# Degree counts in 11-column one-hots, one gather a list, and the inverse root at the end of the first layer

**Trace summary.** The page is one execution under the profiler, slowest core; times in us unless marked ns, Lnnn a source line. Parts: engine busy times, 40 slices in busy tenths (PEclk is TensorE's granted clock), DMA queues, the critical chain, the costliest instruction groups (busy, mean ns, idle before and its releaser), DMA issues. The chain is left out here.

```text
span 3901.7 us, 102065 instructions
## 1 busy us (share of the span) xinstructions
PE 3613.5 (93%) x24664; PEld 3245.9 (83%) x24764; DVE 3366.3 (86%) x9995; ACT 3082.4 (79%) x7263; POOL 2253.9 (58%) x2520
## 2 busy tenths in 40 slices
PE   2699999999999899999999999997999987888888
PEld 2699999999999788888888888886888886887887
DVE  6899999999999588888888888886888886888888
ACT  0688888888888699999999999996777775666666
POOL 6555555555555344444444444444777776777776
PEclk9999999999999999999999999998999998999999
DMA  1455555554555477877877777775777776999998
GB/s 31 126 164 166 164 162 166 165 162 162 167 165 162 162 249 251 250 246 250 249 250 249 251 251 247 250 250 165 233 225 226 227 224 200 301 302 299 302 302 285
DMA packets 389430, 844.55 MB, mean 216 GB/s; under 512 B 69499, under 2 KB 70912, under 8 KB 389346
## 3 DMA queue, kind: packets, MB, share of 16 engines
q1 hardware_dynamic: 310664, 667.95, 49.6%
q0 software_dynamic: 76448, 174.95, 18.4%
q10 hardware_dynamic: 2266, 1.06, 0.1%
HBM read 535.57 MB, written 308.51 MB: 216 GB/s over the span
## 5 line engine op out<-in xcount | busy, mean ns | idle before, releaser
L1498 POOL DMA_INDIRECT c_gat<-g_rows,c_ix x882 | 921.6, 1045 | 339.5 <-issue 221.2
L1253 POOL DMA_INDIRECT b_gat<-h,b_ix x588 | 608.7, 1035 | 273.7 <-POOL b_ix L1250 150.6
L1019 POOL DMA_INDIRECT a_xg<-in_x_dram,a_ix x588 | 591.0, 1005 | 274.5 <-POOL a_ix L1016 150.7
L48 PE MATMUL a_psB<-w_hi,a_at_lo 128*128 128x256 f32 x1568 | 514.1, 328 | 0.3 <-DVE a_at_lo L1080 0.3
L1599 PE MATMUL c_psT<-c_hot,c_gat_lo 128*128 128x480 f32 (+13 forms) x1470 | 488.5, 342 | 0.0
L1599 PE MATMUL c_psT<-c_hot,c_gat_hi 128*128 128x480 f32 (+13 forms) x1470 | 451.0, 327 | 0.0
L49 PE MATMUL a_psB<-w_lo,a_at_hi 128*128 128x256 f32 x1568 | 441.2, 281 | 0.0
L50 PE MATMUL a_psB<-w_hi,a_at_hi 128*128 128x256 f32 x1568 | 440.9, 281 | 0.0
L1608 PE MATMUL c_psZ<-wg,c_sums 128*128 128x128 f32 x3136 | 428.0, 280 | 0.9 <-ACT c_zs L1564 0.9
L1512 DVE TENSOR_SCALAR c_hot<-iota,key_c 128x480 fp32r<-128x480 f16 (+7 forms) x882 | 402.2, 503 | 12.5 <-PEq L757 12.5
L1588 PE MATMUL c_psT<-ident,c_own 128*128 128x128 f32 x1568 | 255.1, 286 | 163.1 <-DVE c_gat_lo L1517 149.7
(11 more groups left out here) (183 smaller groups left out, 10927.4 us busy)
## 6 DMA issues: line engine op xcount, KB each, us to landing
h<-a_hout SPq DMA_DIRECT2D x196, 512.0 KB, 3.1
b_own<-h SPq DMA_DIRECT2D x196, 512.0 KB
c_own<-g_rows SPq DMA_DIRECT2D x392, 256.0 KB
x<-b_xs SPq DMA_DIRECT2D x196, 256.0 KB, 2.0
g_rows<-b_hn SPq DMA_DIRECT2D x196, 256.0 KB, 3.6
g_rows<-c_res SPq DMA_DIRECT2D x196, 256.0 KB
c_xs<-x SPq DMA_DIRECT2D x196, 256.0 KB
a_xg<-in_x_dram SPq DMA_DIRECT2D x195, 256.0 KB, 3.4
```

The costliest lines, as they stand in the source:

```text
L48: nc.tensor.matmul(acc, lo, moving_hi, start=start, stop=False)
L1019: pool.indirect_dma_start(xg[:, r, T + w, :], None, x, bass.IndirectOffsetOnAxis(ap=ix[:, r, w:w + 1], axis=0)).then_inc(gath_loaded[r], 16)
L1253: pool.indirect_dma_start(gat[:, r, w, :], None, h1, bass.IndirectOffsetOnAxis(ap=ix[:, r, w:w + 1], axis=0)).then_inc(gath_loaded[r], 16)
L1498: pool.indirect_dma_start(gat[:, r, w, :], None, g, bass.IndirectOffsetOnAxis(ap=ix[:, r, w:w + 1], axis=0)).then_inc(gath_loaded[r], 16)
```

**Starting point.**

- median of 3 runs: 3907.21 us (3899.39 to 3909.68)
- the profiled execution: 3904.54 us, its span 3901.7 us
- busy share: PE 93%, DVE 86%, ACT 79%, POOL 58%
- granted TensorE clock: 0.989 of full speed
- start of `gin_first` (first a_ instruction): 109.41 us
- start of `gin_second` (first b_ instruction): 1309.89 us

**Computes.**

```python
h = relu(layernorm(x))
# L0: two GIN convolutions
agg = segment_sum(h[src], dst);  h1 = relu(relu((h + agg) @ W1a + b1a) @ W1b + b1b)
agg = segment_sum(h1[src], dst); x1 = x + (relu((h1 + agg) @ W2a + b2a) @ W2b + b2b)
# L1: two GCN layers, each edge list with a loop at every node
deg = segment_sum(1, dst) + 1;   r = rsqrt(deg)
h = relu(layernorm(x1))
for W, b in ((W1, b1), (W2, b2)):
    h = relu(segment_sum((h @ W)[src] * (r[src] * r[dst])[:, None], dst) + b)
out = x1 + h
```

**Modification.** There are three parts. The high one-hot holds 11 columns instead of 32: all three windows use the same iota, the product of window w goes to PSUM partitions 32w to 32w + 31 without accumulation, and the spreading matrix has 96 rows, which add the windows. The convolutions' edges (9 pieces for each of 49 groups, a piece of 128 list entries following the last) come by one gather of 1152 entries a list instead of nine of 128. The four VectorE instructions of the inverse root leave `prepare` and `count_pass` and stand behind VectorE's pipeline in `gin_first`; the square root on ScalarE stays.

```diff
+    HI = WP[0] * T // 16
-        spread_at = sb("spread_at", [32, 4, P])          # spread, counts likewise
+        spread_at = sb("spread_at", [32 * W, 4, P])
# GpSimd
-                made(pool.iota(iota_hi[:, :, :], pattern=[[-WP[0] * T // 16, W], [1, 32]], ...
+                made(pool.iota(iota_hi[:, :, :], pattern=[[0, W], [1, HI]], ...
+                made(pool.memset(hot_hi[:, :, :, :], 0.0))
...
-                    for k in range(9):
-                        pool.indirect_dma_start(run_c[:, kind, k, :], None, lists[kind],
-                                                bass.IndirectOffsetOnAxis(ap=start_c[0:GB, k:k + 1], axis=0)
+                    pool.indirect_dma_start(run_c[:, kind, :], None, lists[kind],
+                                            bass.IndirectOffsetOnAxis(ap=start_c[0:GB, 0:1], axis=0)
# TensorE
-                        ins = nc.tensor.matmul(bank[k][0:32, at:at + 16], hot_hi[:, u, j, :], hot_lo[:, u, j, :],
-                                               start=w == 0, stop=w == W - 1)
+                        ins = nc.tensor.matmul(bank[k][32 * w:32 * w + 32, at:at + 16], hot_hi[:, u, j, :],
+                                               hot_lo[:, u, j, :], start=True, stop=True)
# VectorE
-                nc.vector.tensor_scalar(spread[:, :, :], spread_at[:, :, :], 0.0, None, ALU.is_equal).then_inc(d, 1)
+                for w in range(W):
+                    rows = slice(32 * w, 32 * w + 32)
+                    ins = nc.vector.tensor_scalar(spread[rows, :, :], spread_at[rows, :, :], float(W0[w] - 4 * 32 * w), None,
+                                                  ALU.is_equal)
...
-                        hot_hi[:, u, :, :].rearrange("p (s w) a -> p s w a", w=W),
-                        hi_i[:, at].rearrange("p (s w) -> p s w", w=W).unsqueeze(3).to_broadcast([P, CT, W, 32]),
-                        iota_hi[:, :, :].unsqueeze(1).to_broadcast([P, CT, W, 32]), ALU.is_equal).then_inc(hot_ready, 1)
+                        hot_hi[:, u, :, 0:HI], wide(hi_i[:, at], HI),
+                        iota_hi[:, 0, :].unsqueeze(1).to_broadcast([P, CT * W, HI]), ALU.is_equal).then_inc(hot_ready, 1)
...
-                dve.wait_ge(run_c_in, 16 * 18)
+                dve.wait_ge(run_c_in, 16 * 2)
...
-                dve.wait_ge(root_ready, 1)
-                inverse_root(nc, dve, c, deg, sqdeg, rs0, d, 9 + NB + 9)
# gin_first, VectorE
                 run_pipeline(dve, sh, step, -4, S, K)
+                inverse_root(nc, dve, c, c["deg"], c["sqdeg"], rs0, root_step, 0)
```

More of the change, by code:

```diff
@@ L179, in graph_kernel @@
             "rsdeg": sb("rsdeg", [P, sh.S * T]),
+            "deg": sb("deg", [P, sh.S * T]),
+            "sqdeg": sb("sqdeg", [P, sh.S * T]),
             "sp_passed": ctx.enter_context(nc.semaphore("sp_passed")),
@@ L231, in prepare @@
         base_c = sb("base_c", [GB, 9])
-        later = sb("later", [SB, 9])
         row = sb("row", [SB, G + 1])
@@ L238, in prepare @@
         start_i = sb("start_i", [SB, G], I32)
-        starts = sb("starts", [SB, 1])
-        start_c = sb("start_c", [SB, 9], I32)
-        run_c = sb("run_c", [GB, 2, 9, P], I32)
+        start_c = sb("start_c", [SB, 1], I32)
+        run_c = sb("run_c", [GB, 2, 9 * P], I32)
         srcs_c = sb("srcs_c", [GB, 9, P])
@@ L257, in prepare @@
         lo_i = sb("lo_i", [P, S * W], I32)
-        iota_hi = sb("iota_hi", [P, W, 32], BF16)
+        iota_hi = sb("iota_hi", [P, W, HI], BF16)
         iota_lo = sb("iota_lo", [P, 16], BF16)
@@ L261, in prepare @@
         hot_lo = sb("hot_lo", [P, 2, CT * W, 16], BF16)
-        spread_at = sb("spread_at", [32, 4, P])
[L263 to L267, removed]
+        spread_at = sb("spread_at", [32 * W, 4, P])
+        spread = sb("spread", [32 * W, 4, P], BF16)
+        counts = sb("counts", [32 * W, S, 16], BF16)
         pad_src = sb("pad_src", [1, sh.PAD], I32)
@@ L313, in _ @@
                                allow_small_or_imprecise_dtypes=True))
-                made(pool.iota(iota_hi[:, :, :], pattern=[[-WP[0] * T // 16, W], [1, 32]], base=0, channel_multiplier=0,
+                made(pool.iota(iota_hi[:, :, :], pattern=[[0, W], [1, HI]], base=0, channel_multiplier=0,
                                allow_small_or_imprecise_dtypes=True))
+                made(pool.memset(hot_hi[:, :, :, :], 0.0))
                 made(pool.iota(iota_lo[:, :], pattern=[[1, 16]], base=0, channel_multiplier=0,
@@ L323, in _ @@
                                    allow_small_or_imprecise_dtypes=True))
-                made(pool.iota(later[:, :], pattern=[[P, 9]], base=0, channel_multiplier=0,
-                               allow_small_or_imprecise_dtypes=True))
                 pool.wait_ge(consts, n_consts[0])
@@ L341, in _ @@
                 for kind in (1, 0):
-                    for k in range(9):
-                        pool.indirect_dma_start(run_c[:, kind, k, :], None, lists[kind],
-                                                bass.IndirectOffsetOnAxis(ap=start_c[0:GB, k:k + 1], axis=0)
-                                                ).then_inc(run_c_in, 16)
+                    pool.indirect_dma_start(run_c[:, kind, :], None, lists[kind],
+                                            bass.IndirectOffsetOnAxis(ap=start_c[0:GB, 0:1], axis=0)
+                                            ).then_inc(run_c_in, 16)
             @block.sync
@@ L398, in _ @@
                     nc.scalar.activation(counts[:, lo:hi, :].rearrange("p s b -> p (s b)"),
-                                         bank[k][0:32, 0:(hi - lo) * 16], ACT.Copy).then_inc(bank_read, 1)
+                                         bank[k][0:32 * W, 0:(hi - lo) * 16], ACT.Copy).then_inc(bank_read, 1)
                 act.wait_ge(deg_ready, NB)
-                nc.scalar.activation(sqdeg[:, :], deg[:, :], ACT.Sqrt).then_inc(root_ready, 1)
+                nc.scalar.activation(c["sqdeg"][:, :], c["deg"][:, :], ACT.Sqrt).then_inc(root_ready, 1)
                 act.wait_ge(bias_in, 16)
@@ L485, in _ @@
                 dve.wait_ge(consts, n_consts[0])
-                nc.vector.tensor_scalar(spread[:, :, :], spread_at[:, :, :], 0.0, None, ALU.is_equal).then_inc(d, 1)
+                for w in range(W):
+                    rows = slice(32 * w, 32 * w + 32)
+                    ins = nc.vector.tensor_scalar(spread[rows, :, :], spread_at[rows, :, :], float(W0[w] - 4 * 32 * w), None,
+                                                  ALU.is_equal)
+                ins.then_inc(d, 1)
                 dve.wait_ge(near_in, 16 * (G + 1))
@@ L494, in _ @@
                                                op0=ALU.mult, op1=ALU.add).then_inc(start_ready, 1)
[L495 to L498, removed]
+                nc.vector.scalar_tensor_tensor(out=start_c[:, :], in0=row[:, G:G + 1], scalar=float(P),
+                                               in1=within[:, G:G + 1], op0=ALU.mult, op1=ALU.add).then_inc(start_ready, 1)
                 dve.wait_ge(w_split, 1)
@@ L546, in _ @@
                         iota_lo[:, :].unsqueeze(1).to_broadcast([P, CT * W, 16]), ALU.is_equal).then_inc(hot_ready, 1)
-                dve.wait_ge(run_c_in, 16 * 18)
-                nc.vector.tensor_tensor(keys_c[:, :, :], run_c[:, 1, :, :], wide(base_c[:, :], P), ALU.subtract).then_inc(chain_c, 1)
-                nc.vector.tensor_copy(srcs_c[:, :, :], run_c[:, 0, :, :]).then_inc(chain_c, 1)
-                dve.wait_ge(chain_c, 2)
+                dve.wait_ge(run_c_in, 16 * 2)
+                nc.vector.tensor_tensor(keys_c[:, :, :], run_c[:, 1, :].rearrange("p (k e) -> p k e", k=9), wide(base_c[:, :], P), ALU.subtract).then_inc(chain_c, 1)
+                nc.vector.tensor_copy(srcs_c[:, :, :], run_c[:, 0, :].rearrange("p (k e) -> p k e", k=9)).then_inc(chain_c, 1)
+                dve.wait_ge(chain_c, 1)
                 nc.vector.tensor_scalar(lo_c[:, :, :], keys_c[:, :, :], 0.0, None, ALU.is_ge).then_inc(chain_c, 1)
-                dve.wait_ge(chain_c, 4)
+                dve.wait_ge(chain_c, 3)
                 for k in range(9):
@@ L555, in _ @@
                                                    in1=lo_c[:, k, :], op0=ALU.is_lt, op1=ALU.mult).then_inc(chain_c, 1)
-                dve.wait_ge(chain_c, 13)
+                dve.wait_ge(chain_c, 12)
                 nc.vector.scalar_tensor_tensor(out=held_c[:, :, :], in0=keys_c[:, :, :], scalar=1.0, in1=in_c[:, :, :],
@@ L562, in _ @@
                     dve.wait_ge(spread_done, b + 1)
-                    nc.vector.tensor_scalar(deg[:, b * SB * T:(b + 1) * SB * T], bank[b][:, 0:SB * T], 1.0, None,
+                    nc.vector.tensor_scalar(c["deg"][:, b * SB * T:(b + 1) * SB * T], bank[b][:, 0:SB * T], 1.0, None,
                                             ALU.add).then_inc(deg_ready, 1)
@@ L629, in count_pass @@
         hot_c = sb("hot_c", [EP, 8, NCOL], BF16)
-        deg = sb("deg", [P, NCOL])
-        sqdeg = sb("sqdeg", [P, NCOL])
-        rs0 = sb("rs0", [P, NCOL])
```

(8 more changed lines are left out.)

**Outcome.** New time over old: 0.9941, so faster.

The changed kernel takes 3883.06 us (median of 5 runs, 3878.55 to 3890.95), the kernel before, on the same chip, 3907.08 us (5 runs, 3899.39 to 3909.68). The ratio is 0.9941 with a 95% interval of 0.9926 to 0.9957, that is 17 to 29 us less. The prediction was 3888 us.

The account below looks back on a forecast made before the run. VectorE was taken to set the pace of the first 105 of 3902 us; 11.7 + 8.05 - 1 = 18.8 us off 3907.2 gave 3888 us, range 3878 to 3897.

Parts of the forecast that it names:

- VectorE's comparisons, by their number of elements, bound the counting loop: Counting loop: cutting the wide comparison from 1344 to 462 elements takes it from 1.56 to about 0.63 us.
- A chunk takes 1.40 us: Counting loop: 14 chunks take 19.6 us instead of 31.3, a gain of 11.7 us.
- a risk, a batch of 2.2 us: Counting loop: matmuls into three PSUM quadrants take 2.2 us a chunk; with the root delaying layer two, about 3904 us.
- the forecast of the hand-over: Counting loop: VectorE's 1.30 us a chunk about equals TensorE's 1.29, so passing buffers shows, making 1.40 us.
- The 18 short gathers would have held up the shorter loop: List gathers: the last ends at 79.03 us, the shorter loop near 74; two gathers issued first remove the wait.
- The inverse root, moved out of the first stage to the end of the first layer: End of first stage: moving it gives 8.05 us; about 1 us is given back before the second layer.
- The larger memset on GpSimd: Ahead of the counting loop: it lies before GpSimd waits for VectorE and costs nothing.
- two more VectorE comparisons ahead of the loop: Spreading matrix set-up: they run before the first gathers land and cost nothing.
- the two large terms: First stage: 11.7 us from the counting loop and 8.05 us from the moved inverse root.

**Why the prediction was right, and where its steps missed.**

The changed kernel takes 3883.06 us against 3907.08 us, a ratio of 0.9941 (0.9926 to 0.9957). The direction and the size were right: 18.8 us less were forecast, to 3888 us. The main cause is that VectorE's work sets the length of the first stage, before any convolution, from the counting of the degrees on, and that 20.9 us of it went: 12.86 us in the counting loop and 8.06 us of the inverse root behind it. Of these, 2.72 us were lost again before the loop and 1.2 us at the end of the first layer. That leaves 17.0 us to be seen in the traces (18.2 us at the start of the first layer, less 1.2). The timed difference of 24.0 us has an interval of 17 to 29 us, which just reaches down to it. The 7 us between the two are not explained by any step that was traced. From the first layer's beginning on, the profiled kernels of this study take 3789.1 to 3802.4 us, and three kernels with one part of the change undone, timed together with the kernel before, were 2.6, 13.9 and 8.4 us faster than it where their traces give 4.0, 16.5 and 10.0. So the traced gains are borne out there, and scatter is enough for the 7 us, though it is not shown to be all of them.

- *VectorE's comparisons, by their number of elements, bound the counting loop.* Right, and it is most of the gain. A comparison of 462 elements instead of 1344 was put at 0.63 us and took 0.64. With the 32 columns put back and all else as changed, a chunk took 2.24 us again (14 chunks 31.34 us instead of 18.46), though its 42 matmuls stayed at 0.57 us, and the ratio to the kernel before was 0.9995 (0.9985 to 1.0004).

- *A chunk takes 1.40 us, since TensorE's 1.29 us of matmuls, as long as VectorE's work on a chunk, show in the hand-over of the buffers between the two.* This term was mis-sized: a chunk took 1.32 us, the loop gained 12.86 us and not 11.7. The prediction left the matmuls at 1.29 us and gave the three PSUM quadrants (groups of 32 partitions) no effect except as a risk, a batch of 2.2 us. They more than halved the batch of 42 matmuls, to 0.57 us, and TensorE fell out of the way. With all products sent to one quadrant again the batch took 1.30 us and a chunk 1.385 us, whether the three windows' products were added or not; the forecast of the hand-over was sound and the batch it stood on was not. The Trainium skill, in "TensorEngine Tiling (Array Packing)", section Key Properties, says that different tiles of the array can load weights and multiply in parallel; these traces are in line with it, 13.6 ns a matmul (0.57 us / 42) with three quadrants in turn against 31 ns with one.

- *The 18 short gathers would have held up the shorter loop.* Wrong, and without effect on the sum. The step took the end of the last gather, 79.03 us, as fixed. But beside the loop the gathers went one to a chunk at both lengths that ran: 2.23 us apart at 2.24 us a chunk, 1.32 apart at 1.32, which is near the 1.26 us that they take ahead of the loop. With nine gathers a list put back the last was issued at 71.27 us, VectorE did not wait, and the first layer began 0.5 us later, all of it from before the loop. In these traces the long gathers are worth half a microsecond at most.

- *The inverse root, moved out of the first stage to the end of the first layer, gives 8.05 us and about 1 us is lost there.* Right: 8.06 and 1.2 us. With the root put back the first layer began at 99.46 us instead of 91.21 and the idle stretch between the layers was 8.81 us instead of 2.03.

- *The larger memset on GpSimd and two more VectorE comparisons ahead of the loop cost nothing.* Wrong for the memset, which cost 2.7 us; right for the comparisons, behind which VectorE still idled 8.21 us for gathers. The step asked only whether GpSimd was needed meanwhile; nobody waited for the memset, but VectorE's comparison of 588 elements beside it, begun at 6.39 us in both kernels, went from 2.46 to 5.61 us, and the row index, the list gathers and the loop all follow from that comparison. With the memset moved to a time when VectorE waited for data the comparison took 2.47 us and the first layer began at 88.54 us instead of 91.21. The kernel before had a hint of it: there the same comparison takes 2.46 us the first time and 0.51 to 0.74 us the three times that it comes later, so some 2 us of delay stood there already. Other set-up work of GpSimd runs beside it, but that this is the cause no run here tests. The Trainium skill, in the "GPSIMD Engine Reference", section Specifications, says that GpSimd's interfaces to SBUF are shared with VectorE and that the two contend when VectorE runs in a 2-port mode or reads two SBUF inputs. The trace agrees that they hold each other up, in both directions: the memset stretched the comparison, and the loop's comparisons, with two SBUF inputs, stretched a gather's time on GpSimd from 0.95 to 1.95 us beside chunks of 2.24 us, and to 1.02 us beside chunks of 1.32 us. In which mode the stretched comparison ran, no run here shows.

The two misses that touch the sum pulled against each other, 1.2 us more in the loop and 2.7 us less ahead of it, so the sum of the traced gains (17.0 us) lies close to the forecast 18.8; that much of the closeness is luck. What held was the mechanism of the two large terms.

**What to carry to other kernels.**

In a stage where one engine never idles, count that engine's elements: the part of a change that cuts them is the part that pays, and a faster partner (here TensorE, 1.29 to 0.57 us) is worth only the hand-over, 0.93 us. Work put on an idle engine is not free when it runs beside the engine on the path; look at what runs at the same time, and not only at who waits for it. And when a loop gets shorter, what was paced by the loop can get shorter with it, as the gathers here did from 2.23 to 1.32 us, so its old end time is no bound.

**What the runs showed of the hardware.**

- Matmuls of 128x32 weights and 16 columns take 13.6 ns each when they go to three groups of 32 PSUM partitions in turn, and 31 ns each when all go to one group, with or without accumulation.
- A memset of 2688 bf16 elements a partition on GpSimd (2.33 us) made a VectorE comparison beside it 3.15 us longer, and the same memset took 2.36 us where it was moved, with VectorE waiting for data as it began.
- A gather on GpSimd took 0.96 us for 49 rows of 4608 bytes, as for rows of 512 bytes (0.95 us), where VectorE was idle. The second of these large gathers took 1.96 us in the changed kernel, where it began at 49.58 us, just behind a VectorE subtraction of two SBUF inputs (49.53, 0.96 us), and 0.95 us with 32 columns put back, where it began just ahead of that subtraction (49.53 against 49.60).
